# Two attention layers over 16 graphs: the bias sum, the selections, the squares and the opening's splits are placed anew

## What was changed

- The bias sum `add_bo` of a body's next graph goes from slot 41 to slot 32, and in the opening to other slots, with its output projection.
- In each slot VectorE makes the selection ahead of the banks that it empties.
- The squares for the norms go from ScalarE to GpSimd, for all graphs but the first.
- Fills and steps of a body move by one or two slots.
- In the opening (graphs 0 and 1 and the first parts of graph 2) VectorE reads the bank of h0_turn, q0 and k0 itself and writes both parts, in place of ScalarE's copy and GpSimd's two steps. It did so for the folded weights already.

```diff
 FILLS = (
-    ("k0", 1, 1, 1), ("v0", 1, 0, 6), ("out_proj", 0, 1, 7), ("v0", 1, 1, 8), ("finish", -2, 1, 9),
-    ("h1_turn", 0, 0, 10), ("h1_turn", 0, 1, 12), ("mv", 0, 0, 14), ("mv", 0, 1, 15), ("mv", 0, 2, 16), ("mv", 0, 3, 18),
-    ("q1", 0, 0, 20), ("k1", 0, 0, 22), ("n_turn", 0, 0, 25), ("q1", 0, 1, 27), ("k1", 0, 1, 30), ("finish", -1, 0, 31),
+    ("k0", 1, 1, 1), ("v0", 1, 0, 5), ("out_proj", 0, 1, 7), ("v0", 1, 1, 8), ("finish", -2, 1, 9),
+    ("h1_turn", 0, 0, 10), ("h1_turn", 0, 1, 11), ("mv", 0, 0, 14), ("mv", 0, 1, 15), ("mv", 0, 2, 17), ("mv", 0, 3, 19),
+    ("q1", 0, 0, 21), ("k1", 0, 0, 24), ("n_turn", 0, 0, 26), ("q1", 0, 1, 27), ("k1", 0, 1, 30), ("finish", -1, 0, 31),
...
 STEPS_AT = (
-    ("m_square", 0, 2, 17), ("m_square", 0, 3, 19), ("m_sums", 0, 1, 19), ("m_norms", 0, 1, 19), ("n_scale", 0, 1, 20),
-    ("ln0_stats", 2, 0, 25), ("ln0_apply", 2, 0, 25), ("ln0_stats", 2, 1, 28), ("ln0_apply", 2, 1, 28),
+    ("m_square", 0, 2, 18), ("m_square", 0, 3, 20), ("m_sums", 0, 1, 21), ("m_norms", 0, 1, 21), ("n_scale", 0, 1, 22),
+    ("ln0_stats", 2, 0, 26), ("ln0_apply", 2, 0, 26), ("ln0_stats", 2, 1, 28), ("ln0_apply", 2, 1, 28),
...
-    ("mask0", 2, 0, 27), ("mask1", 0, 0, 31), ("mask0", 2, 1, 35), ("mask1", 0, 1, 36),
+    ("mask0", 2, 0, 27), ("mask1", 0, 0, 31), ("add_bo", 1, 0, 32), ("mask0", 2, 1, 35), ("mask1", 0, 1, 36),
     ("q1_parts", 0, 1, 38), ("k1_parts", 0, 1, 39),
-    ("add_bo", 1, 0, 41), ("mask0", 2, 2, 42), ("mask1", 0, 2, 45),
+    ("mask0", 2, 2, 42), ("mask1", 0, 2, 45),
...
 HEAD_FILLS, body 0:
-        ("mv", 0, 0, 12), ("mv", 0, 1, 13), ("mv", 0, 2, 14), ("mv", 0, 3, 15), ("q1", 0, 0, 16), ("k1", 0, 0, 17),
-        ("out_proj", 1, 0, 19), ("n_turn", 0, 0, 21), ("q1", 0, 1, 22), ("k1", 0, 1, 23),
-        ("h0_turn", 2, 0, 25), ("h0_turn", 2, 1, 26), ("q0", 2, 0, 28), ("k0", 2, 0, 29), ("q0", 2, 1, 31)),
+        ("mv", 0, 0, 12), ("mv", 0, 1, 13), ("mv", 0, 2, 14), ("mv", 0, 3, 15), ("q1", 0, 0, 16), ("k1", 0, 0, 18),
+        ("n_turn", 0, 0, 20), ("q1", 0, 1, 22), ("k1", 0, 1, 23),
+        ("h0_turn", 2, 0, 24), ("h0_turn", 2, 1, 25), ("q0", 2, 0, 27), ("k0", 2, 0, 28), ("out_proj", 1, 0, 29),
+        ("q0", 2, 1, 31)),
...
+SPLIT_BY_DVE = ("h0_turn", "q0", "k0", "fold")
...
+        early = [(task, g, part) for here in HEAD_FILLS.values() for task, g, part, _ in here if task in SPLIT_BY_DVE]
+        self.split_by_dve = {t: n for n, t in enumerate(t for t in self.by_bank if t in early)}
...
 vector, empty(key):
+                elif key in plan.split_by_dve:
+                    high, low = parts_of(task, part)
+                    whole = src_tiles if task == "fold" else src[:, :]
+                    if task == "h0_turn":
+                        nc.vector.tensor_scalar(high, whole, 0.0, None, ALU.max).then_inc(early_high, 1)
+                    else:
+                        nc.vector.tensor_copy(high, whole).then_inc(early_high, 1)
+                    dve.wait_ge(early_high, plan.split_by_dve[key] + 1)
+                    if task == "h0_turn":
+                        nc.vector.scalar_tensor_tensor(out=low, in0=whole, scalar=0.0, in1=high.bitcast(F32), op0=ALU.max,
+                                                       op1=ALU.subtract).then_inc(emptied, 1)
+                    else:
+                        nc.vector.tensor_tensor(low, whole, high.bitcast(F32), ALU.subtract).then_inc(emptied, 1)
...
 vector, the walk over the slots:
+                if plan.lagged(a, LAG_SELECT):
+                    select(plan.lagged(a, LAG_SELECT))
                 for key in plan.fills[a]:
                     if plan.out[key][0] == "dve":
                         empty(key)
-                if plan.lagged(a, LAG_SELECT):
-                    select(plan.lagged(a, LAG_SELECT))
...
 scalar, step:
-                if task == "m_square":
+                if task == "m_square" and g == 0:
...
 gpsimd, step:
+                elif task == "m_square" and g >= 1:
+                    wait_out(pool, "mv", g, part)
+                    nc.gpsimd.tensor_tensor(squares[:, part, :], tok1[:, part, :], tok1[:, part, :],
+                                            ALU.mult).then_inc(squared, 1)
```

More of the change, by code:

```diff
@@ L85 @@
         ("m_square", 0, 2, 14), ("m_square", 0, 3, 15), ("m_sums", 0, 1, 16), ("m_norms", 0, 1, 16), ("n_scale", 0, 1, 17),
[2 rows of a table removed]
[2 rows of a table added]
     1: (("q1_parts", 0, 1, 2), ("k1_parts", 0, 1, 3), ("ln1_stats", 1, 0, 5), ("ln1_apply", 1, 0, 5)),
 }
-EMPTIES = {"v0": "act", "pv": "act", "out_proj": "dve", "mv": "dve", "finish": "dve", "fold": "dve", "fold_bias": "dve"}
+EMPTIES = {"v0": "act", "pv": "act", "out_proj": "dve", "mv": "dve", "finish": "dve", "fold_bias": "dve"}
+SPLIT_BY_DVE = ("h0_turn", "q0", "k0", "fold")
 SPLIT_TASKS = ("h0_turn", "q0", "k0", "h1_turn", "q1", "k1", "n_turn")
@@ L159, in __init__ @@
         self.by_bank = [t for here in self.fills for t in here]
+        early = [(task, g, part) for here in HEAD_FILLS.values() for task, g, part, _ in here if task in SPLIT_BY_DVE]
+        self.split_by_dve = {t: n for n, t in enumerate(t for t in self.by_bank if t in early)}
         self.bank_no = {t: n for n, t in enumerate(self.by_bank)}
-        self.staged = [t for t in self.by_bank if t[0] in SPLIT_TASKS and not kept_whole(t[0], t[2])]
+        self.staged = [t for t in self.by_bank if t[0] in SPLIT_TASKS and t not in self.split_by_dve and not kept_whole(t[0], t[2])]
         self.stage_no = {t: n for n, t in enumerate(self.staged)}
@@ L173, in __init__ @@
         for t in self.by_bank:
-            engine = EMPTIES.get(t[0], "act")
+            engine = "dve" if t in self.split_by_dve else EMPTIES.get(t[0], "act")
             emptied[engine] += 1
@@ L296, in attention_layers @@
         split_high, split_low, bias_widened = sem("split_high"), sem("split_low"), sem("bias_widened")
-        fold_high = sem("fold_high")
+        early_high = sem("early_high")
         scores_ready, masked, exped, turned, turn_copied = (
@@ L324, in wait_parted @@
         def wait_parted(eng, task, g, part):
-            eng.wait_ge(parted, plan.parted_no[task, g, part] + 1)
+            if (task, g, part) in plan.split_by_dve:
+                wait_out(eng, task, g, part)
+            else:
+                eng.wait_ge(parted, plan.parted_no[task, g, part] + 1)
         def parts_of(task, part):
+            if task == "fold":
+                w = {FOLD_GCN: mv_w[:, :, :, 1], FOLD_Q: q1_w, FOLD_K: k1_w}[part]
+                return w[:, 0], w[:, 1]
             if task in ("h0_turn", "h1_turn"):
@@ L339, in whole_of @@
             return q1_whole[:, :] if task == "q1" else k1_whole
-        def fold_of(part):
-            w = {FOLD_GCN: mv_w[:, :, :, 1], FOLD_Q: q1_w, FOLD_K: k1_w}[part]
-            return w[:, 0], w[:, 1]
         def split_of(i):
@@ L565, in await_operands @@
                         pe.wait_ge(split_low, SPLITS)
-                        wait_out(pe, "fold", 0, FOLD_K)
+                        wait_parted(pe, "fold", 0, FOLD_K)
                 elif task == "n_turn":
```

## What the kernel has to compute

```python
h = jnp.maximum(_layernorm(x, axis=-1), 0.0)
x = x + _L0_gnn_ref(h, adj, Wq, Wk, Wv, Wo, bo)      # 4 heads of 64: masked softmax attention, @ Wo + bo
h = jnp.maximum(_layernorm(x, axis=-1), 0.0)
x = x + _L1_gnn_ref(h, adj, map_w, map_b, q_w, q_b, k_w, k_b, gcn_map_w, gcn_map_b, gcn_W)
```

```python
# layer 1: 8 heads of 32
m = embs @ map_w.T + map_b
n = sem / jnp.maximum(jnp.linalg.norm(sem, axis=-1, keepdims=True), COS_EPS)   # sem: m by heads
cos = jnp.einsum('bhsd,bhtd->bhst', n, n)
cos_adj = (cos * (~sm) > THRESHOLD)
p_attn = jax.nn.softmax(jnp.where(sm, NEG, scores), axis=-1) * keep            # scores from q, k of m
adj = cos_adj * p_attn
out = jax.nn.relu((adj @ sem_h @ gcn_W.T) / (adj.sum(-1, keepdims=True) + 1.0))
```

## Where the time went without the edit

| what | value |
| --- | --- |
| time, median of 3 runs | 1671.05 us (1664.54 to 1672.3) |
| the profiled execution | 1673.27 us, span 1671.5 us, mean granted TensorE clock 0.984 |
| busy over the span | PE 1520.2 us (91%), ACT 1174.1 us (70%), DVE 1055.1 us (63%), POOL 986.0 us (59%) |
| 700 to 1100 us, of 400 us | PE 374.91, ACT 294.44, DVE 264.32, POOL 248.38 us; granted clock 1.00 |
| 0 to 40, 40 to 80, 80 to 120, 120 to 160 us, PE busy of 40 us each | 22.30, 33.81, 37.47, 25.62 us; granted clock 1.00, 0.91, 1.00, 0.79 |
| the same four stretches, DVE busy | 12.13, 15.42, 14.10, 9.60 us |
| the same four stretches, POOL busy | 23.66, 28.02, 24.68, 31.26 us |
| POOL's cast of a high part, 128x512 (L884) | 613 ns mean, 64 times for h_high |
| chain that ended last, by line of POOL and DVE | POOL x_kept L899 2%, DVE prob L648 2%, DVE prob L636 2%, POOL h_low L886 1% |

### One profiled run, no edit

How to read it: one execution, slowest core, us unless ns; L and a number is a source line. 1 busy time by engine, 2 the same in 40 slices (tenths; PEclk the granted TensorE clock), 3 DMA queues, 4 the chain that set the end, 5 groups by cost and what they waited for, 6 DMA issues and landing times.

```text
span 1671.5 us, 39777 instructions
## 1 busy us (share of the span) xinstructions
PE 1520.2 (91%) x13612; PEld 1192.8 (71%) x13612; DVE 1055.1 (63%) x3389; ACT 1174.1 (70%) x2773; POOL 986.0 (59%) x1272
## 2 busy tenths in 40 slices
PE   5886999999899999999989999999989999999797
PEld 4674777777677777777777777777767777777665
DVE  3332666767666666757667575675766667566587
ACT  3553777867777776777867777686777777677587
POOL 6767674756747476674756657475664747653420
PEclk9997999999999999999999999999999999999899
DMA  4002323333222332223233212332223233213150
GB/s 126 14 13 103 138 102 139 115 115 104 92 97 102 139 115 102 80 96 122 111 140 115 96 58 102 140 114 114 97 94 103 102 140 115 102 57 131 67 205 24
DMA packets 88949, 172.99 MB, mean 103 GB/s; under 512 B 12464, under 2 KB 55984, under 8 KB 88752
## 3 DMA queue, kind: packets, MB, share of 16 engines
q1 hardware_dynamic: 88752, 170.46, 27.7%
HBM read 27.81 MB, written 8.39 MB: 22 GB/s over the span
## 4 chain that ended last, share of the span: by engine, by line
PE 57%; issue 13%; ACT 12%; POOL 11%; DVE 6%; DMA 0%; DVEq 0%; POOLq 0%; ACTq 0%
PE work L457 15%; PE turn L437 10%; PE work L509 6%; ACT prob L760 6%; PE work L515 6%; PE score L471 6%; PE score L483 5%; PE score L478 5%; ACT prob_t L769 4%; POOL x_kept L899 2%; DVE prob L648 2%; PE work L593 2%; DVE prob L636 2%; PE work L437 2%; POOL h_low L886 1%
## 5 line engine op out<-in xcount | busy, mean ns | idle before, releaser
L636 DVE CUSTOM_DVE_ANT_0 prob<-score,mask_sb 128x512 f32<-128x512 f32 x768 | 524.7, 685 | 364.3 <-PE score L478 275.4
L760 ACT ACTIVATE prob<-prob,row_min 128x512 f32<-128x512 f32 x768 | 559.7, 729 | 130.0 <-DVE row_min L636 128.1
L769 ACT COPY prob_t<-turn 128x512 f32<-128x512 f32 x768 | 447.2, 584 | 251.2 <-PE turn L437 249.8
L437 PE MATMUL turn<-ident,prob 128*128 128x128 f32 x3072 | 467.4, 275 | 19.2 <-POOL prob L933 10.3
L437 PEld LDWEIGHTS turn<-ident,prob 128*128 128x128 f32 x3072 | 379.2, 141 | 114.1 <-DVE prob L648 19.3
L648 DVE SCALAR_TENSOR_TENSOR prob<-score,prob 128x512 f32<-128x512 f32 x512 | 349.2, 685 | 4.3 <-PE score L483 3.4
L933 POOL TENSOR_SCALAR prob<-prob,sum 128x512 f32<-128x512 f32 x256 | 177.6, 696 | 188.9 <-DVE sum L644 181.6
L483 PE MATMUL score<-stacks 128*128 128x512 f32 x512 | 220.7, 436 | 28.0 <-DVE prob L648 25.7
L478 PE MATMUL score<-stacks 128*128 128x512 f32 x512 | 237.7, 465 | 1.7 <-DVE row_min L636 1.6
L509 PE MATMUL work<-prob_t,v_sb 128*64 128x128 f32 x2048 | 141.2, 280 | 28.7 <-ACT prob_t L769 25.9
L471 PE MATMUL score<-k_parts,q_parts 64*128 64x512 f32 x1024 | 154.4, 419 | 13.0 <-DVE prob L648 8.1
(11 more groups left out here) (100 smaller groups left out, 2278.0 us busy)
## 6 DMA issues: line engine op xcount, KB each, us to landing
stacks<-parts SPq DMA_DIRECT2D x384, 256.0 KB, 2.5
stacks<-parts SPq DMA_DIRECT2D x256, 128.0 KB, 2.2
tok<-x_dram SPq DMA_DIRECT2D x16, 512.0 KB, 3.8
adj_raw<-adj_dram SPq DMA_DIRECT2D x32, 256.0 KB, 4.6
x_kept<-x_dram SPq DMA_DIRECT2D x16, 512.0 KB, 4.0
out_dram<-x_kept SPq DMA_DIRECT2D x16, 512.0 KB, 3.1
tok_v<-wq_dram SPq DMA_DIRECT2D x1, 256.0 KB, 4.6
tok_v<-wk_dram SPq DMA_DIRECT2D x1, 256.0 KB, 4.8
```

What stands on the lines that cost most here:

```text
L437: return nc.tensor.transpose(dst, src, ident[:, :])
L636: nc.vector.tensor_tensor_reduce(out=prob[:, r, :], in0=score_bank[plan.score_ring[u.n] % SCORE_BANKS][:, :], in1=(mask0, mask1)[layer][:, ...
L760: nc.scalar.activation(prob[:, r, :], prob[:, r, :], ACT.Exp, bias=row_min[:, r:r + 1], scale=-1.0, accum_out=total).then_inc(exped, 1)
L769: nc.scalar.copy(prob_t[:, u.n % TURN_RING].rearrange("p c q -> p (c q)"), turn_bank[u.n % 2][:, :]).then_inc(turn_copied, 1)
```

## Expected

TensorE was taken to bound the steady state, busy about 94% of it. From 1671 us, 32 us for 14 bodies and 10 us for the opening were subtracted, giving about 1629 us, between 1606 and 1652 us.

## Measured

Faster: a run takes 3.4% less time than it did.

The kernel takes 1612.45 us (median of 4 runs, 1612.32 to 1612.88) against 1669.06 us before (1664.54 to 1672.3): a ratio of 0.9663, 95% interval 0.9638 to 0.9689, 56.6 us less by the medians. The profiled execution took 1612.88 us, span 1611.1 us, 60.4 us under the span before.

What follows compares the result with a forecast made beforehand.

Steps and rivals of the forecast that it cites:

- the opening: Layer 0's splits on VectorE instead of ScalarE and GpSimd: ceiling near 18 us, about 10 us left after new waits.
- The steady bodies: Steady state, one body per graph: net about 2.3 us won in each of 14 bodies, 32 us.
- the closer turns: Turns one slot closer together in a body: win half of TensorE's 1.1 us wait for the operands' low part.
- the bias sum's place: GpSimd's bias sum moved to its idle stretch at slot 32: TensorE's wait for VectorE's late selection shrinks, 1.8 us a body.
- Selections ahead of banks: VectorE's selection before the banks it empties in a slot: perhaps 0.3 us a body won.
- Squares on GpSimd: GpSimd takes over four squares, each an estimated 0.64 us; delayed splits may cost 0.3 us a body.
- The feared outcome: GpSimd, waiting for banks it squares, delays normalised rows and splits over 3 us a body: about 1685 us; slower, chance 0.03.

## Review

### Why the prediction was right, and where its terms were off

The time was forecast at 1629 us, within 1606 to 1652; it came out at 1612.45 us. The direction and the main mechanism held, and the gain was 56.6 us where 42 were expected. The steady bodies, one for each graph, gave what was forecast for them: 2.38 us each where 2.3 were counted. That agreement is partly luck, since the bias sum won 0.8 us a body more than counted and the closer turns lost 0.3 us where 0.5 were to be won; selections, squares and the other moves together came to about 0.1 us, forecast as nothing net. What the sum missed lies in the opening, 18.1 us in place of 10, and in the tail, where the two profiles are 9.2 us apart.

**Main cause: the bias sum's place.** The argument was that VectorE, in order, stands behind GpSimd's bias sum at the output projection's bank, that TensorE then waits for VectorE's selection, and that slot 32 lies in an idle stretch of GpSimd. This is shown. VectorE stood 53.2 us behind the sum in twelve bodies before, and not at all with the sum at slot 32. With the bias sum alone moved to slot 32 the kernel fell from 1665.1 us (the kernel before, timed beside it) to 1631.55 us and a body from 99.1 to 96.5 us, the larger part of the whole gain; with it alone put back to slot 41 the changed kernel rose from 1612.45 to 1639.6 us and a body from 96.7 to 98.77 us. The Trainium skill, "TensorE: Matmul & The Clock Gate", section "Architectural detail: the array is 16× 32×32, not 1× 128×128", says that ScalarE's and VectorE's queues are strictly first in, first out; the trace agrees: in the kernel with the selections alone moved ahead, VectorE did nothing for 3.82 us but wait for the sum, and the next row minimum followed behind it.

The size was off: 1.8 us a body were counted, 2.57 measured. The trace before had 2.0 us of TensorE's wait at one line, and the total was taken to be a little less, as if something would be given back. Instead TensorE's whole idle time fell from 6.3 to 4.0 us a body: over six bodies at a granted clock of 1.00 it was busy for 556.64 of 594.51 us before and for 555.32 of 579.14 us with the bias sum alone moved. Beside the wait for the selection, that of the product with the values for ScalarE's copies fell as well, from 22.2 to 19.2 us in twelve bodies. The remaining 0.2 us a body stand as busy time of TensorE for the same matmuls; why it is less stays open.

**Selections ahead of banks.** 0.3 us a body were counted for them. Alone in the kernel before they made a body 1.87 us shorter and the kernel 1637.72 us. But this is mostly the same stall eased a second way: VectorE still stood behind the sum, and the body with the bias sum alone moved (96.5 us) is no longer than that of the whole change (96.7 us), which has both. What could be left for them is a wait of 7.0 us in twelve bodies, 0.6 us each, of TensorE's layer 0 score products for VectorE's selection: it stands with the bias sum alone moved and is gone in the changed kernel. The two were not run together without the rest, so the 0.3 us are neither shown nor refuted. What is shown is that each of the two alone takes away TensorE's 23.8 us at the cosine product, so that their gains (2.57 and 1.87 us a body) must not be added; the whole change, which has both, won 2.38 us.

**The closer turns.** This step failed: "the turns one slot closer together should win half" of the 1.1 us a body that TensorE waited for the low part. The wait went altogether, and one of 1.24 us for a work bank came in its place. The product with the values has a bank in slot 11 as well, so that with the second turn at 11 three fills follow each other on two work banks, and the third waits until ScalarE has copied out the first. With the turn alone put back to slot 12 that wait was gone, 0.68 us for the low part was there, and a body took 96.4 us instead of 96.7. The move costs 0.3 us a body where 0.5 us were counted as won.

**Squares on GpSimd.** Their size was estimated at 0.64 us from a subtraction of twice the width; the profile after has 0.61 us. TensorE's turns wait 9.5 us in place of 2.9 us, from 300 to 1500 us, for rows that GpSimd scales: 0.55 us a body more, above the 0.3 us allowed for. The squares were not run alone, but the changed kernel's timeline shows what stands ahead of the longer of the two such waits in a body:

```profile
861.70 2.93 POOL L929 TENSOR_TENSOR inv_norm<-norm,minus_half 128x16 f32<-128x16 f32 x1
...
864.72 0.69 POOL L952 TENSOR_SCALAR prob<-prob,sum 128x512 f32<-128x512 f32 x1
...
865.47 0.66 PE L444 MATMUL turn<-ident,prob 128*128 128x128 f32 x4 [0.58 <-POOL prob L952]
```

It is the inverse square root of the norms (L929), which the change moves from slot 19 to 21. The last square ended at 855.5 us, and GpSimd was idle for 3.74 us after it, so this row speaks for the moved step and not for the squares. The feared outcome, GpSimd holding up the kernel by over 3 us a body, did not come; the 1685 us named for it do not follow from 3 us either, since 14 x 3 us on 1629 us make 1671.

**The opening.** 10 us were counted; graph 1's norms start 18.1 us earlier. VectorE's splits alone gave 11.9 us, at 1.42 us for the pair where 1.3 were estimated; about 2 of these 11.9 us are clock, by the estimate from the matmuls behind the opening's longest wait. Three steps on two engines, each behind other items of its queue, became two on one engine that was idle for most of the opening. Left out of the sum were the opening's other slots: with all of the change the norms came 6.2 us earlier still. Most of that is probably the main cause once more, since TensorE in the kernel before waited 5.1 us there for the bank of graph 1's output projection, which VectorE could empty only behind the bias sum, and the changed kernel has no such wait; these slots were not run alone.

**The tail** was not in the sum. The profiles differ there by 9.2 us, but about 7 us of it go with the clock that the execution before was granted, 0.83 of full speed from 1540 to 1580 us; with the tail's code unchanged and a clock of 1.00, the kernel with the splits alone was 7.1 us quicker from graph 14's norms to the end.

**How far two parts go.** The bias sum and the splits together, and nothing else, gave a ratio of 0.9694 (0.9678 to 0.971) to the kernel before; the whole change gave 0.9663 (0.9638 to 0.9689). In device time that is 1621.94 against 1612.45 us. At graph 14's norms, ahead of the tail, the whole change is 3.7 us in front, and the rest of the difference goes with a lower clock in the tail of the two parts' execution.

### What to carry to other kernels

In an in-order queue, look for the item that waits longest for another engine and ask what stands behind it; then look for an idle stretch of the engine that it waits for, early enough, and move the cause there, rather than guard one of the things behind it. Before adding up gains, ask which of them remove the same wait: here each of two remedies took 1.9 to 2.6 us off a body by itself, and the whole change, which has both, 2.4 us. A fill moved closer to its neighbours can pay at its consumer and lose at the banks, so count how many fills then fall on the ring of banks within the time that it takes to empty one.

### What the runs showed of the hardware

A two-input subtraction of 128x512 elements takes 1.28 us on GpSimd and 0.69 us on VectorE, while a one-input copy into fp32r takes 0.61 us on GpSimd and 0.69 us on VectorE (which reads from the matmul's bank in both rows). The Trainium skill, "GPSIMD Engine Reference", section "4.1 Engine selection", puts GpSimd at about half of VectorE's speed with two inputs and near its rate with one; these rows agree, with a ratio of 1.9 and of 0.9. Of a split, the subtraction is thus the step that gains from the change of engine.

TensorE's granted clock fell in some of the stretches that are thin in matmuls (0.79 from 120 to 160 us before, with 25.62 us of matmuls in 40). Behind a wait of 4.82 us in the opening before it was 0.52, near the lower of its two levels (1.2 of 2.4 GHz), and eight score products took 2.08 us where eight take 1.20 us at the higher one. It does not fall in every execution alike: in the same code of the tail it was 0.83 over 40 us in one execution and 1.00 in another. Within one set of runs the kernel before took 1663.18 us at a mean granted clock of 0.991 and 1672.04 us at 0.984. So several microseconds between two profiles, and between the medians of two sets, can come from the clock; a small gain is better read from the length of a body in a stretch at 1.00, as here from the stores.
